# Weight-code sums shared out anew among VectorE, an accumulating DMA and GpSimd, with all engines' steps in another order

**Trace summary.** One profiled execution on the slowest core, in us unless ns is written; L12 is line 12 of the kernel. 1 busy time (PEld: TensorE's weight loads), 2 busy tenths in 40 slices (PEclk: granted clock), 3 DMA queues, 4 the chain that ended last, 5 costly groups with the idle time before them and its releaser, 6 DMA issues.

```text
span 552.7 us, 6871 instructions; the slowest of 8 cores (527.4 to 552.7 us)
## 1 busy us (share of the span) xinstructions
PE 478.9 (87%) x2192; PEld 316.5 (57%) x2192; DVE 420.4 (76%) x594; ACT 363.2 (66%) x513; POOL 194.9 (35%) x168
## 2 busy tenths in 40 slices
PE   4785678999899999999999999799986996985895
PEld 3442234744655564674574574358474795875884
DVE  3666669895998899889999986997867852646543
ACT  2464957784786788689579676779994843661211
POOL 2200043342505604511571452164544006965000
PEclk9977989899999999999999999899988998995999
DMA  6926586699699999997799999679985588800001
GB/s 168 331 73 112 197 176 136 128 202 234 140 203 278 198 244 279 186 278 235 139 236 188 268 197 285 179 147 218 365 184 135 156 245 297 282 0 1 1 1 38
DMA packets 38082, 101.70 MB, mean 184 GB/s; under 512 B 5904, under 2 KB 11664, under 8 KB 36640
## 3 DMA queue, kind: packets, MB, share of 16 engines
q1 hardware_dynamic: 28976, 61.92, 40.4%
q0 software_dynamic: 6912, 24.19, 23.1%
q10 hardware_dynamic: 2160, 15.17, 8.0%
HBM read 68.36 MB, written 8.72 MB: 139 GB/s over the span
## 4 chain that ended last, share of the span: by engine, by line
PE 36%; DVE 15%; DMA 15%; ACT 12%; issue 12%; SPq 7%; POOL 2%; ACTq 0%; DVEq 0%; POOLq 0%
PE m_p_in L1697 16%; DMA q_acc<-q_left 8%; ACT q_count L280 4%; PE m_p_ou L1697 4%; ACT q_left L287 4%; DVE m_cv L939 4%; DMA m_dn<-in_dn 2%; DMA m_dab<-dat 2%; PE m_p_bg L61 2%; PE m_p_turn L61 2%; DVE q_acc L300 2%; PE m_p_in L61 2%; DMA k_raw<-dq_down 2%; PE m_p_st L1883 2%; PE m_p_ou L1883 2%
## 5 line engine op out<-in xcount | busy, mean ns | idle before, releaser
L1697 PE MATMUL m_p_in<-m_xn,m_w 128*128 128x512 f32 (+2 forms) x640 | 225.6, 505 | 20.2 <-DVE m_cv L939 19.3
L1697 PEld LDWEIGHTS m_p_in<-m_xn,m_w 128*128 128x128 f32 x640 | 122.3, 197 | 101.9 <-issue 91.9
L287 ACT ACTIVATE q_left<-q_count 128x1024 f32<-128x1024 int8 (+2 forms) x112 | 111.4, 1019 | 22.7 <-DMA q_acc<-q_left 22.4
L939 DVE SCALAR_TENSOR_TENSOR m_cv<-m_p_in,m_cp,m_cv 128x511 f32<-128x511 f32 (+2 forms) x144 | 97.2, 696 | 25.9 <-ACT m_cv L1400 20.0
L280 ACT ACTIVATE q_count<-q_w 128x1024 int8<-128x1024 f32 (+2 forms) x112 | 111.0, 1015 | 1.6 <-DMA m_dn<-in_dn 1.6
L306 POOL DMA_DIRECT2D q_acc<-q_left x48 | 43.3, 917 | 134.9 <-DVE q_acc L300 73.0
L1400 ACT ACTIVATE m_cv<-m_p_in,m_cp 128x512 f32<-128x512 f32 (+1 forms) x48 | 35.3, 737 | 47.0 <-PE m_p_in L1697 47.0
L300 DVE TENSOR_TENSOR q_acc<-q_acc,q_left 128x1024 f32<-128x1024 f32 (+2 forms) x48 | 55.2, 1170 | 3.4 <-ACT q_left L287 3.4
L1697 PE MATMUL m_p_ou<-m_ow,m_y 128*128 128x512 f32 x112 | 51.6, 604 | 0.0
L1000 DVE TENSOR_TENSOR_SCAN m_dec<-m_dab,m_eye 128x1024 f32<-128x1024 f32 x16 | 39.2, 2450 | 7.2 <-DMA m_dab<-dat 7.2
L838 POOL TENSOR_TENSOR m_rs<-m_ve,m_half 128x2 f32<-128x2 f32 x8 | 10.3, 1294 | 75.3 <-DVE m_ve L1038 75.3
(11 more groups left out here) (221 smaller groups left out, 757.5 us busy)
## 6 DMA issues: line engine op xcount, KB each, us to landing
m_w<-in_w SPq DMA_DIRECT2D x40, 512.0 KB, 8.1
q_acc<-q_left POOLq DMA_DIRECT2D x30, 512.0 KB, 5.3
m_dab<-dat SPq DMA_DIRECT2D x16, 512.0 KB, 11.8
m_ow<-in_ow SPq DMA_DIRECT2D x14, 512.0 KB, 10.3
q_acc<-q_left POOLq DMA_DIRECT2D x12, 448.0 KB, 8.1
q_w<-in_w ACTq DMA_DIRECT2D x5, 1024.0 KB, 7.9
dq_rows<-q_acc ACTq DMA_DIRECT2D x5, 1024.0 KB, 4.8
k_raw<-dq_rows SPq DMA_DIRECT2D x20, 256.0 KB, 8.4
```

What stands on the lines that cost most here:

```text
L287: act.activation(self.slot(self.left, m, self.ring), self.slot(self.count, m, self.counts), ACT.Relu, bias=self.both[self.pair(m)], scale= ...
L939: dve.scalar_tensor_tensor(out=out, in0=bank("conv", g, j)[:, first + begin - d:first + width - d], scalar=kept.cp[:, g, j, TAPS - 1 - d:T ...
L1697: last = pe.matmul(out, stat(k), mov(k), start=(k == 0), stop=(k == KD - 1))
```

**Timings so far.**

- time, median of 3 runs: 551.67 us (551.39 to 554.79)
- profiled execution, span of its slowest core: 552.7 us
- PE / DVE / ACT / POOL busy: 478.9 / 420.4 / 363.2 / 194.9 us
- DMA: 101.70 MB, mean 184 GB/s
- queue of the accumulating DMA (q0): 24.19 MB, 23.1% of the 16 engines' span

**Computes.**

```python
def nf4_quant_dequant(w):
    flat = w.reshape(-1, 64)
    absmax = jnp.max(jnp.abs(flat), axis=1, keepdims=True)
    normalized = flat / jnp.where(absmax == 0, 1.0, absmax)
    bounds = (NF4_CODE[:-1] + NF4_CODE[1:]) * 0.5
    idx = jnp.searchsorted(bounds, normalized)
    return (NF4_CODE[idx] * absmax).reshape(shape)
...
proj = jnp.einsum('bld,pd->blp', hidden_states, in_proj_w)   # 512 -> 10304
for k in range(K):                                           # K = 4 taps
    conv = conv + pad[:, k:k + L, :] * conv_weight[:, k]
xBC = jax.nn.silu(conv)
def step(state, inp):                                        # 64 heads, 8 groups
    state = state * dA_t[..., None, None] + dtx_t[..., None] * B_t[:, :, None, :]
    y_t = jnp.einsum('bhpn,bhn->bhp', state, C_t)
y = y + x * D; yn = y * rsqrt(mean(y * y) + EPS) * norm_weight * silu(gate)
s = jnp.einsum('bli,di->bld', yn, out_proj_w)
...
gate, up = x @ dq1.T, x @ dq2.T                              # 512 -> 1376
h = silu(gate) * up @ dq3.T                                  # 1376 -> 512
# then the second layer: attention over 16 x 16 scores of a token, and 16 experts
```

**Change tried.** Of the seven pairs of code steps VectorE adds pairs 0 to 2 (it was 0 to 3), the accumulating DMA pair 3 alone (it was 4 to 6), and GpSimd itself adds pairs 4 to 6 with a tensor_tensor on 128x1024 (it was none). The ring, the counts and the lefts are as they were. Every engine's list is put in another order, that of the first group, the groups, and the last group with the start of the feed-forward net. Three waits move: the wait for the constants and the one for TensorE's `one` go from the head of VectorE's, ScalarE's and TensorE's lists to the steps that read them, and the wait for the stored decay rows goes to the loads that read those. A constant of -0.5 is kept from the norm phase instead of being set twice more.

```diff
-BY_VECTOR = 4
+BY_VECTOR, BY_DMA = 3, 1
...
     def summed(self, eng, m):
         if self.pair(m) < self.by_vector:
             eng.wait_ge(self.added, self.adds(m + 1))
+        elif self.pair(m) >= self.from_pool:
+            eng.wait_ge(self.pooled, self.pool_adds(m) + 1)
         else:
             eng.wait_ge(self.landed[m % HALVES], self.landings(m % HALVES, m + 1))
...
-    def add_by_dma(self, pool, m):
-        if self.pair(m) >= self.by_vector:
+    def add_by_pool(self, pool, m):
+        acc, left = self.half(self.acc, m), self.slot(self.left, m, self.ring)
+        if self.pair(m) >= self.from_pool:
             pool.wait_ge(self.left_ok, m + 1)
             self.summed(pool, m - HALVES)
-            pool.dma_start(self.half(self.acc, m), self.slot(self.left, m, self.ring), accum_op=ALU.add).then_inc(self.landed[m % HALVES], 16)
+            pool.tensor_tensor(acc, acc, left, ALU.add).then_inc(self.pooled, 1)
+        elif self.pair(m) >= self.by_vector:
+            pool.wait_ge(self.left_ok, m + 1)
+            self.summed(pool, m - HALVES)
+            pool.dma_start(acc, left, accum_op=ALU.add).then_inc(self.landed[m % HALVES], 16)
...
# ScalarE, the groups (one of seven passes)
             for i in range(GROUPS - 1):
                 at = QFIRST + QSTEPS * i
-                code_counts(at, at + 1)
                 silu_conv(i, 0)
                 evacuate(i, 5)
+                code_counts(at, at + 1)
                 code_counts(at + 1, at + 2)
-                skip(i, 0)
-                skip(i, 1)
+                code_counts(at + 2, at + 3)
                 code_left(at, at + 1)
+                code_left(at + 1, at + 2)
+                code_left(at + 2, at + 3)
                 silu_gate(i - 1, 0)
...
# VectorE, the groups
                 weigh_x(i, 0)
                 code_adds(at, at + 1)
-                code_adds(at + 1, at + 2)
-                code_adds(at + 2, at + 3)
+                gated(i - 1)
+                variance(i - 1)
                 tap(i + 1, 0, 1)
                 weigh_x(i, 1)
                 tap(i + 1, 0, 2)
-                variance(i - 1)
                 tap(i + 1, 0, 3)
-                gated(i - 1)
...
# GpSimd, the groups
             for i in range(GROUPS - 1):
                 at = QFIRST + QSTEPS * i
-                code_adds(at, at + 1)
                 square(i - 1)
                 sum_squares(i - 1)
+                inverse_root(i - 1)
                 code_adds(at + 1, at + 2)
-                inverse_root(i - 1)
...
# TensorE, the groups
                 convolved(i + 1, 0)
+                squares(i - 1)
                 turn_x(i, 1)
-                squares(i - 1)
                 convolved(i + 1, 1)
+                project(i - 1, 0)
...
-                project(i - 1, 0)
                 convolved(i + 1, 3)
                 inter(i, 0)
+                turn_x(i, 3)
                 turn_b(i, 3)
-                turn_x(i, 3)
-                to_state(i, 2)
                 intra(i, 0)
                 convolved(i + 1, 4)
+                to_state(i, 2)
+                convolved(i + 1, 5)
+                project(i - 1, 1)
+                inter(i, 1)
                 intra(i, 1)
-                inter(i, 1)
-                project(i - 1, 1)
-                convolved(i + 1, 5)
...
# heads of the lists
-            dve.wait_ge(kept.const_ld, 48)
...
-            act.wait_ge(kept.const_ld, 48)
-            code_counts(0, 1)
             evacuate(0, 0)
             evacuate(0, 1)
+            codes.load(act, 1, piece_of(ins["w123"], 1))
+            code_counts(0, 1)
...
-            pe.wait_ge(const_ok, 2)
             convolved(0, 0)
```

More of the change, by code:

```diff
@@ L100, in __init__ @@
         self.ident = sb("ident", [P, P])
+        self.half, self.half_ok = sb("half", [P, 1]), sem("half_ok")
         self.raw = sb("raw", [P, AHEAD, 3, DM])
@@ L159, with __init__ @@
 class Codes:
-    def __init__(self, nc, stack, name, pieces, ring, by_vector, w=None, over=None):
+    def __init__(self, nc, stack, name, pieces, ring, by_vector, by_dma, w=None, over=None):
         def sb(n, s, d=F32):
@@ L175, in sem @@
             return stack.enter_context(nc.semaphore(f"{name}_{n}"))
-        self.pieces, self.ring, self.by_vector = pieces, ring, by_vector
+        self.pieces, self.ring, self.by_vector, self.from_pool = pieces, ring, by_vector, by_vector + by_dma
         self.counts = min(ring, COUNTS)
@@ L190, in __init__ @@
         self.seq, self.norm, self.done = (sem(n) for n in ("seq", "norm", "done"))
-        self.landed = [sem(f"landed{h}") for h in range(HALVES)]
+        self.landed = [sem(f"landed{h}") for h in range(HALVES if by_dma else 0)]
         self.counted, self.left_ok, self.added = (sem(n) for n in ("counted", "left_ok", "added"))
+        self.pooled = sem("pooled") if self.from_pool < len(PAIRS) else None
         code = np.array(NF4, np.float32)
@@ L336, in norm_phase @@
         stat, mv = sb("stat", [P, NT, 6]), sb("mv", [P, NT, 2])
-        ve, rstd, half = sb("ve", [P, NT]), sb("rstd", [P, NT]), sb("half", [P, 1])
+        ve, rstd = sb("ve", [P, NT]), sb("rstd", [P, NT])
         xhat = sb("xhat", [P, 2, DM])
@@ L343, in norm_phase @@
         id_ld, wdt_ld = sem("id_ld"), sem("wdt_ld")
-        half_ok, stats, mean_var, var_eps, rstd_ok = (sem(n) for n in ("half_ok", "stats", "mean_var", "var_eps", "rstd_ok"))
+        stats, mean_var, var_eps, rstd_ok = (sem(n) for n in ("stats", "mean_var", "var_eps", "rstd_ok"))
         normed, turned, copied = sem("normed"), sem("turned"), sem("copied")
@@ L375, in _ @@
         def _(pool):
-            pool.memset(half[:], -0.5).then_inc(half_ok, 1)
-            pool.wait_ge(half_ok, 1)
+            pool.memset(kept.half[:], -0.5).then_inc(kept.half_ok, 1)
+            pool.wait_ge(kept.half_ok, 1)
             for n in range(NT):
@@ L381, in _ @@
                 pool.wait_ge(var_eps, n + 1)
-                pool.tensor_tensor(rstd[:, n:n + 1], ve[:, n:n + 1], half[:], ALU.pow).then_inc(rstd_ok, 1)
+                pool.tensor_tensor(rstd[:, n:n + 1], ve[:, n:n + 1], kept.half[:], ALU.pow).then_inc(rstd_ok, 1)
         @block.vector
@@ L499, in main_phase @@
         sq, sg = sb("sq", [P, XT * OWN]), sb("sg", [P, XT, OWN])
-        ve, rs, half, one = sb("ve", [P, OT]), sb("rs", [P, OT]), sb("half", [P, 1]), sb("one", [P, 1])
+        ve, rs, one = sb("ve", [P, OT]), sb("rs", [P, OT]), sb("one", [P, 1])
         dab_at = -(-nc.sbuf_base // 32) * 32
@@ L612, in main_phase @@
         over = Arena(nc, "t_", dab_at + 2 * 4 * HPG * P)
-        late = Codes(nc, ctx, "late", [TILE_BLOCKS], 2, len(PAIRS),
+        late = Codes(nc, ctx, "late", [TILE_BLOCKS], 2, len(PAIRS), 0,
                      x1[:].rearrange("p a d -> p (a d)").rearrange("p (o c) -> p o c", o=1), over)
@@ L617, in main_phase @@
         stat, mv = over("stat", [P, OT, 6]), over("mv", [P, OT, 2])
-        t_ve, rstd, t_half = over("ve", [P, OT]), over("rstd", [P, OT]), over("half", [P, 1])
+        t_ve, rstd = over("ve", [P, OT]), over("rstd", [P, OT])
         sc = over("sc", [P, OT, QK, QK])
@@ L867, in normalise_late @@
                 late.normalise(pool, 0)
-            pool.memset(half[:], -0.5).then_inc(const_ok, 1)
             pool.memset(one[:], 1.0).then_inc(const_ok, 1)
             codes.normalise(pool, 0)
-            pool.wait_ge(const_ok, 2)
-            code_adds(0, 5)
+            code_adds(0, 1)
             for i in range(GROUPS - 1):
                 at = QFIRST + QSTEPS * i
-                code_adds(at, at + 1)
                 square(i - 1)
                 sum_squares(i - 1)
+                inverse_root(i - 1)
                 code_adds(at + 1, at + 2)
-                inverse_root(i - 1)
                 code_adds(at + 2, at + 3)
-                code_adds(at + 3, at + 7)
-                decay_state(i)
-                code_adds(at + 7, at + 13)
+                code_adds(at + 3, at + 4)
+                code_adds(at + 4, at + 5)
+                code_adds(at + 5, at + 6)
+                code_adds(at, at + 1)
+                code_adds(at + 6, at + 7)
+                decay_state(i)
+                code_adds(at + 7, at + 8)
+                code_adds(at + 8, at + 9)
+                code_adds(at + 9, at + 10)
+                code_adds(at + 10, at + 11)
+                code_adds(at + 11, at + 12)
+                code_adds(at + 12, at + 13)
                 add_z(i, 0)
@@ L917, in _ @@
                 pool.wait_ge(var_eps, c + 1)
-                pool.tensor_tensor(rstd[:, c:c + 1], t_ve[:, c:c + 1], t_half[:], ALU.pow).then_inc(rstd_ok, 1)
+                pool.tensor_tensor(rstd[:, c:c + 1], t_ve[:, c:c + 1], kept.half[:], ALU.pow).then_inc(rstd_ok, 1)
             low_expert(MT - 1)
@@ L1274, in _ @@
                 tap(i + 1, 2, 1)
-                tap(i + 1, 1, 3)
-                weigh_x(i, 2)
                 mix(i, 0)
+                tap(i + 1, 2, 2)
+                tap(i + 1, 2, 3)
```

(155 more changed lines are left out.)

246 lines of the change are left out of this document (124 added, 122 removed).

**Forecast.** TensorE was taken to bound the kernel once the groups run evenly, but not in the first pass or round the border. Gains of 5, 4 and 2 us sum to 552 less 11, so 541 us, range 526 to 553 us.

**Outcome.** Slower: a run takes 2.4% more time than it did.

The changed kernel took 566.86 us (median of 4 runs, 562.58 to 570.06) against 553.23 us of the kernel before in the same comparison: a ratio of 1.0239, 95% interval 1.0165 to 1.0313. Slower, where 541 us was forecast. In some executions the cores of one die are granted a lower clock, whatever the kernel, and the time is some per cent longer: such runs are left out of the ratios and intervals, here one of the kernel before that took 592.59 us.

What follows compares the result with a forecast made beforehand.

Steps and rivals of the forecast that it cites:

- VectorE was to get 19 us lighter: In the groups, 16 of VectorE's 48 adds of 1.17 us are taken away, some 19 us in all.
- GpSimd's sums: Sums of 48 lefts become GpSimd adds, 2.4 to 3.0 us each, 115 to 145 us; GpSimd stays below the pass.
- Shorter sums: Shorter sums empty the ring sooner; ScalarE stood 22.4 us for lefts that a DMA had not yet added.
- TensorE's wait for VectorE's taps: A lighter VectorE taps sooner; TensorE stood 19.3 us for the taps, which hold its two banks.
- The first pass: Between 26 and 76 us, with 18 us idle on TensorE, it may give 4 us.
- a gain of some 5 us: In the even passes TensorE has about 2 us in 50 to give, so some 5 us over 300.
- The border to the feed-forward net: Where TensorE is busy 41.85 of 50 us, the change may give 2 us.
- The counter-case: GpSimd's in-order adds block the ring, ScalarE evacuates late, seven passes lose 1.5 us each: 562 us; slower by over 1% 0.11.

Runs made afterwards that it cites:

- a second comparison: The changed kernel, unaltered, timed once more beside the kernel before: 572.57 us against 555.86, ratio 1.0268 (1.0196 to 1.0340).

**Why the prediction was wrong.**

The prediction was 541 us, and the change to be 2% faster; it was 2.4% slower (1.0239, 1.0165 to 1.0313; a second comparison gave 1.0268).

The main cause: the 48 sums of 128x1024 or a little less that GpSimd now makes, 2.57 us each. They stand in GpSimd's in-order list ahead of steps that others wait for, and they read SBUF while VectorE's two-input operations do. With the sums cut to 32 columns, and all else of the change in place, the kernel took 549.67 us, 3.4% below the kernel before on the same chip (569.19 us; 0.966, 0.962 to 0.970). With GpSimd held as long by fills that read nothing, it took 562.99 us, 1.0% below (0.990, 0.985 to 0.995). On that chip the clock of cores 0 to 3 is near 0.90; on cores 4 to 7 alone the slowest took 525.3 us with short sums, 555.8 with fills and 555.3 in the kernel before. So the time for which GpSimd is held costs 13 us by the first count and 30 us by the second. The reads come on top, an estimate of 20 us by the first and 6 to 13 us by the second, as the changed kernel was timed on other chips only.

Step by step, the two that failed first:

- VectorE was to get 19 us lighter. It gave up 16 adds of 1.17 us and ended 23 us heavier, 443.3 us busy for 420.4. This step failed because it priced VectorE's remaining work at its old durations. The scan went from a mean of 2.45 to 3.27 us (16 of them, 13 us), the gating from 0.58 to 0.91 us (32, 11 us), first adds and scalings of pieces by 8 us more. All of these read two tensors from SBUF. Measured against the 402 us that the forecast implies, VectorE is 42 us too busy. Some 26 us go with GpSimd's sums: with the new sharing in the old order it was busy 428.0 us, and with the sums cut to 32 columns it came down to 416.8. The other 14 or so go with the new order, in which GpSimd's own steps meet VectorE's more often: with the old sharing in the new order it was busy 434.0 us for 420.4. The rows for this stood in the trace of before. One of its scans took 3.37 us where the median was 2.28, and GpSimd squared a 128x1024 tile under it:

```profile
280.98 1.89 POOL L824 TENSOR_TENSOR m_sq<-m_y 128x1024 f32<-128x1024 f32 x1
281.66 3.37 DVE L1000 TENSOR_TENSOR_SCAN m_dec<-m_dab,m_eye 128x1024 f32<-128x1024 f32 x1
282.95 3.14 POOL L830 TENSOR_TENSOR m_sq<-m_sq 128x512 f32<-128x512 f32 x1
```

- GpSimd's sums were to take 2.4 to 3.0 us each, 115 to 145 us in all, and to cost nothing, as a pass has room for them. The price was right: 2.57 us, 122.5 us. That they cost nothing is the second step that failed, and by cores 4 to 7 the larger. Room by busy time was the wrong question. GpSimd was 35% busy, but its idle time before was waiting in order for the variance (75.3 us) and the state, and the time when a group's squares are due is not when it idles. TensorE, which had not waited for the squares, waited 29.2 us for them.
- Shorter sums were to empty the ring of lefts sooner, and so end ScalarE's wait of 22.4 us. They did not: ScalarE waited 18.4 us for GpSimd's sums and 4.5 us for the DMA, 22.9 us in all. A sum of 2.6 us is shorter than a landing of 5 to 8 us, but sums of one engine queue behind one another and behind its group steps, while landings overlap: in the kernel before they were issued 1 to 6 us apart for the most part.
- TensorE's wait for VectorE's taps was to fall. It did, from 19.3 to 7.9 us; another took its place.
- The first pass was to give 4 us. It gave more: between 26 and 76 us TensorE worked 40.52 us instead of 31.61 and issued 136 matmuls instead of 80. By 376 us both kernels had issued 1,320, so the later passes lost all of that where a gain of some 5 us was forecast. Which of the moved waits and steps gave the start, no run tells.
- The border to the feed-forward net was to give 2 us. It is where the kernel fell behind: 421 matmuls from 376 to 476 us, for 500 before, and the last piece of codes was sent off 14 us later (448.1 for 434.0 us), after which both kernels need another 118 us. The chain of waits there runs through GpSimd's code sums and squares without a gap for 13 us.
- The counter-case, 562 us by an in-order GpSimd list that blocks the ring, came near in size. It had the in-order list right, but not the way: the ring held ScalarE no longer than before (22.9 for 22.4 us), and it was TensorE that stood for the squares. It lacked VectorE's stretch too, so that its number came near is in part luck.

Was it the order? With the old sharing in the new order the kernel took 594.04 us (1.043, 1.036 to 1.051), with the new sharing in the old order 597.98 us (1.052, 1.041 to 1.063). Neither half is good alone. The first has ScalarE waiting 57.9 us for DMA landings, as the new order makes lefts in close rows; the second has the sums' cost without an order made for them. With the sums nearly free, order and sharing together would be worth 3.4%.

What stays open: by which wait the cost arrives. Moving TensorE's step for the squares later cut its wait from 29 to 12.6 us and changed the time by nothing that can be told (1.0237 against 1.0268), as ScalarE's wait for the ring grew to 37.2 us. The lateness of GpSimd's list is shown; no single wait carries it. Open too is the split between held time and reads. The kernel with fills was not timed in the same comparison as the changed kernel, and the two counts above differ. The fills hold GpSimd 132.5 us and the sums 122.5, so the held part is, if anything, a little too large by them.

**What to carry to other kernels.**

Before work is given to an idle GpSimd, list the VectorE operations that read two tensors from SBUF: each of them that meets a GpSimd operation reading SBUF waits its turn (11 of the 12 scans under which GpSimd worked took 3.1 to 4.25 us instead of 2.28), and GpSimd waits too. Here VectorE gave up adds of 19 us and was busy 42 us more than that left it, some 26 of them by the new sums and the rest in the new order. Count not GpSimd's busy share but what stands in its in-order list in front of the steps that others wait for. Test a new sharing and a new order together and each alone: here both halves alone were worse than the whole, and neither told what the length of the sums cost.

**What the runs showed of the hardware that was not expected.**

- VectorE and GpSimd take turns, they do not share. A scan that began 1.13 us before a GpSimd sum ended took 3.29 us for its 2.28, and the next sum, which began during the scan, took 4.37 us where the one ahead of it took 2.38. A scan that began 0.05 us before a sum took its bare 2.28 us, and that sum 4.40. The Trainium skill's page "SBUF — State Buffer", section "Who interferes with whom", has the order of issue decide which of the two is blocked, and these rows agree.
- Operations with one operand in PSUM are untouched: the mixing of the decay, 128x1024, took 1.22 us without and 1.21 us with GpSimd under it, the tap of 128x511 0.73 and 0.74 us.
- A GpSimd fill of 128x1024 (0.95 us) does not touch a VectorE scan: 2.28 to 2.31 us with fills under it. The same section of the Trainium skill's page "SBUF — State Buffer" excepts GpSimd instructions that only write, and these rows agree.
